# Adapter, up, expert and gate weights multiplied together on chip, one matrix per batch, and a new order of the engines' work

## The chip, the core and the metric

The kernel runs on one core of a Trainium2 chip. The metric is device time in microseconds (us), lower is better. TensorE (PE) multiplies, VectorE (DVE), ScalarE (ACT) and GpSimd (POOL) work on SBUF, and SyncE (SP) issues most of the transfers.

## The reference

The input is x of 4 batches x 256 tokens x 256 features. Layer 0 is paged attention (8 heads, 4 key/value groups, heads of 32, window 128), then an int8 linear layer. Layer 1 is a linear layer with one of 8 low-rank adapters per batch, then a feed-forward part. The half that the change touches:

```python
    def _L1_cond_ref(x, W, A, Bm, scalings, adapter_idx):
        H = jnp.einsum('btd,od->bto', x, W)
        A_b = A[adapter_idx]
        B_b = Bm[adapter_idx]
        s_b = scalings[adapter_idx]
        xa = jnp.einsum('btd,brd->btr', x, A_b)
        delta = jnp.einsum('btr,bor->bto', xa, B_b)
        delta = jax.lax.stop_gradient(delta * s_b[:, None, None])
        return H + delta

    def _L1_ffn_ref(x, W_up, W_down, W_gate, W_expert):
        logits = jnp.einsum('bsd,ed->bse', x, W_gate)
        routing_weights, selected_experts = jax.lax.top_k(logits, TOP_K)
        shared_out = jnp.einsum('bsd,od->bso', jax.nn.relu(jnp.einsum('bsd,od->bso', x, W_up)), W_down)
        rw = jax.nn.softmax(routing_weights, axis=-1)
        expert_out = jnp.einsum('bsd,do->bso', x, W_expert)
        moe_out = jnp.sum(rw, axis=-1, keepdims=True) * expert_out
        return shared_out + moe_out
    x = x + _L0_ffn_ref(_L0_cond_ref(x, ..., itok_Bx257_0_4111, itok_B_37_3939), L0_ffn_weight, L0_ffn_bias)
    x = x + _L1_ffn_ref(_L1_cond_ref(x, ..., itok_B_0_6), L1_ffn_W_up, L1_ffn_W_down, L1_ffn_W_gate, L1_ffn_W_expert)
```

## The kernel before

The 1024 tokens are 8 tiles of 128 tokens, two per batch b; a tile has the number n or m. Everything is float32 but the rounded integers (bfloat16). Each engine has its own program, written out by hand as a list of calls; calls on different engines wait for each other by counting semaphores (`dve_x1`, `act_pT` and so on), and the order of the calls in each list is the order in which the engine works.

In front of the tiles stands a part on all batches: products for keys, values and queries, a search for the rows of the cache on VectorE, normalising and rotating (`query_step`, and `rotate_scale_q` on GpSimd for batches 2 and 3), the 12 `gather` transfers of GpSimd, rounding of the integer weight (`int_weight` on VectorE, its transposes on TensorE), and `adapter(b)`: TensorE forms the low-rank product A^T B scaled for batch b, ScalarE copies it to `w_eff` (`adapter_part`), and GpSimd adds the weight W (`adapted_weight`). Fourteen products that nothing reads (`keep_busy`) stand in TensorE's list there.

Then each tile passes these steps, interleaved over the tiles. TensorE `scores(n)` into four banks of PSUM; ScalarE and VectorE `fold` the two halves of a band of 256 keys into 128; VectorE `maximum`; ScalarE `exps` (eight exponentials of 128x128, in two halves); VectorE `normalise`; TensorE `turn_probs` (8 transposes); ScalarE `turned_probs` copies them; GpSimd `older` masks a second copy; TensorE `attend`; ScalarE `attended`; TensorE `output`; VectorE `quantise`; TensorE `turn_rounded`, ScalarE `turned_rounded`; TensorE `int_product`; VectorE `residual` gives x1; TensorE `turn_x1`, ScalarE `turned_x1` (tile x1T, on k_raw); TensorE `adapted` (h from x1T and w_eff), ScalarE `adapted` copies h (hT, on k_sq); TensorE `up` and `expert` (the expert's 256 columns and the 8 logits) from hT; ScalarE `up` (relu); VectorE `gate_in`, ScalarE `gate`, VectorE `gated`; TensorE `shared`; VectorE `finished`; SyncE stores.

TensorE's products and transposes all come from two helper lines, L1075 (`mm`) and L1078 (`turn`). One float32 product shows as two MATMUL records in the trace. The four banks of ps_scores hold one tile's scores; ps_turn (2 banks), ps_a and ps_b hold everything else.

Of the kernel before, what the change touches and what calls it, by code (L numbers as in the profile page):

```python
# [77 lines left out]
W_O, W_1, W_UP, W_DOWN, W_EXP, W_GATE = (k * D for k in range(6))  # L78
W_REST = W_GATE + N_EXP
# [4 lines left out]
L_A, L_B, L_S, NLORA = 0, D, 2 * D, 2 * D + 1  # L84


def build(nc, x, x_turned, k_blocks, v_blocks, w_qkv_in, w_rest_in, w_int, lora, ints, floats, consts, out):
    with ExitStack() as ctx:
# [14 lines left out]
        ps_a = ctx.enter_context(nc.psum_tensor("ps_a", [P, 512], F32))  # L103
        ps_b = ctx.enter_context(nc.psum_tensor("ps_b", [P, 512], F32))
# [21 lines left out]
        w_eff = sb("w_eff", [P, B, DC, D])  # L126
# [56 lines left out]
        def view(t, pattern, **dims):  # L183
# [31 lines left out]
        hT = view(k_sq, "(r c t) -> p r c t", r=2, c=DC)  # L215
# [28 lines left out]
            sem("dve_sel"), sem("act_sel"), sem("pe_eff"), sem("act_eff"), sem("pool_eff"))  # L244
        dve_wscale, dve_wround, pe_wi, act_wi = sem("dve_wscale"), sem("dve_wround"), sem("pe_wi"), sem("act_wi")
# [8 lines left out]
        pe_x1T, act_x1T, pe_h, act_h, pe_u, act_u = (  # L254
            sem("pe_x1T"), sem("act_x1T"), sem("pe_h"), sem("act_h"), sem("pe_u"), sem("act_u"))
# [21 lines left out]
        def _(sp):  # L277
# [1247 lines left out]
```

## Time and profile before

Three runs gave 139.73, 139.60 and 138.56 us, median 139.6. The profiled execution took 138.58 us, of which its span is 136.8 us and 1.78 us lie around it.

| engine | busy us | share of the span | instructions |
|---|---|---|---|
| TensorE | 107.1 | 78% | 780 |
| VectorE | 105.7 | 77% | 244 |
| ScalarE | 84.0 | 61% | 264 |
| GpSimd | 58.8 | 43% | 68 |

Of the chain of work that ended last, 44% of the span is VectorE and 39% TensorE. TensorE's granted clock was 0.938 of full speed on average. Transfers moved 9.97 MB; between 7 and 14 us, where the weights come in, the page has 322 and 367 GB/s. Busy is the union of an engine's instructions; a busy share under 100% on the engine that bounds a stage is waiting, and the chain and the timeline say for what.

### The profile page before, as it was taken

The page shows a single profiled execution, that of the slowest core. Times are in us where ns is not written, and L with a number is a line of the kernel's source. Part 1 is how long each engine was busy: PE and PEld are TensorE (multiplying, and loading weights), DVE is VectorE, ACT ScalarE, POOL GpSimd, SP SyncE. Part 2 cuts the span into 40 slices and gives each one's busy share as a digit, 9 for nine tenths or more (in the row PEclk, how much of TensorE's full clock was granted, in tenths as well). Part 3 has the DMA queues.
Part 4 walks back from the last instruction along what each step waited for, and adds up shares of the span by engine and source line. Part 5 has one row for each costly group of instructions (what it writes and reads, how often), then busy time and mean ns, then how long its engine had stood idle before and what let it go on. Part 6 is the DMA issues. An engine that isn't in the chain of part 4 may idle for free.

```text
span 136.8 us, 2412 instructions
## 1 busy us (share of the span) xinstructions
PE 107.1 (78%) x780; PEld 83.2 (61%) x780; DVE 105.7 (77%) x244; ACT 84.0 (61%) x264; POOL 58.8 (43%) x68
## 2 busy tenths in 40 slices
PE   0039999953996650997881999999798999999990
PEld 0037888832883430845640677695596688699980
DVE  0179999999999879948999594889988676774543
ACT  2018497799207799559992249959576884423330
POOL 7048629200478889799696190009003303300000
PEclk9999999999999975579997579999999999999999
DMA  0799919965033221000010000000020000020112
GB/s 23 185 322 367 167 23 300 360 199 162 25 95 115 79 77 38 5 0 0 0 38 0 5 0 2 0 5 0 0 69 14 0 0 0 5 77 0 45 34 77
DMA packets 9616, 9.97 MB, mean 73 GB/s; under 512 B 1304, under 2 KB 8252, under 8 KB 9532
## 3 DMA queue, kind: packets, MB, share of 16 engines
q1 hardware_dynamic: 7320, 6.41, 14.5%
q0 software_dynamic: 704, 2.16, 6.5%
q10 hardware_dynamic: 1580, 1.25, 3.5%
q8 instruction: 6, 0.10, 0.3%
q14 instruction: 6, 0.05, 0.1%
HBM read 7.13 MB, written 2.69 MB: 72 GB/s over the span
## 4 chain that ended last, share of the span: by engine, by line
DVE 44%; PE 39%; ACT 6%; DMA 4%; issue 3%; SPq 1%; ACTq 0%; DVEq 0%
PE ps_turn L1075 10%; PE ps_b L1075 9%; DVE probs L934 8%; PE ps_a L1075 8%; PE ps_turn L1078 6%; ACT probs L572 5%; DMA ints_bc<-in_ints 4%; PE ps_scores L1075 4%; DVE var L828 2%; DVE folded L920 2%; DVE rot_b L851 2%; DVE rot_a L854 2%; DVE rot_a L853 2%; DVE neg_max L927 2%; ACT folded L562 1%
## 5 line engine op out<-in xcount | busy, mean ns | idle before, releaser
L572 ACT ACTIVATE probs<-folded,neg_max 128x128 f32<-128x128 f32 x64 | 24.9, 398 | 0.0
L412 POOL TENSOR_SCALAR_AFFINE_SELECT turned<-turned 128x1024 f32<-128x1024 f32 x8 | 9.4, 1180 | 34.0 <-ACT turned L580 34.0
L1075 PE MATMUL ps_scores<-w_qkv,xT 128*128 128x256 f32 x48 | 12.6, 422 | 9.1 <-DMA xT<-in_x_turned 9.1
L378 POOL DMA_INDIRECT kv<-kv_rows,idx x12 | 11.8, 986 | 13.8 <-DMA kv_rows<-kv_new 10.7
L934 DVE TENSOR_TENSOR probs<-probs,rden 128x1024 f32<-128x1024 f32 x8 | 16.4, 2048 | 0.3
L1075 PEld LDWEIGHTS ps_scores<-w_qkv,xT 128*128 128x128 f32 x48 | 10.1, 214 | 10.6 <-issue 9.0
L1078 PE MATMUL ps_turn<-cst,probs 128*128 128x128 f32 x64 | 10.2, 313 | 7.0 <-DVE probs L934 7.0
L1078 PEld LDWEIGHTS ps_turn<-cst,probs 128*128 128x128 f32 x64 | 8.5, 161 | 9.2 <-issue 8.0
L580 ACT COPY turned<-ps_turn 128x1024 f32<-128x1024 f32 x8 | 8.1, 1015 | 7.9 <-PE ps_turn L1078 7.9
L920 DVE COPY_PREDICATED folded<-cst,ps_scores 128x512 f32<-128x512 uint32 x16 | 11.1, 727 | 2.1 <-ACT folded L562 2.1
L572 ACT ACTIVATION_READ_ACCUMULATOR probs<-folded,neg_max 128x1 f32 x64 | 12.6, 196 | 0.0
L562 ACT COPY folded<-ps_scores 128x512 f32<-128x512 f32 x16 | 9.0, 592 | 3.2 <-PE ps_scores L1075 3.1
L1075 PE MATMUL ps_scores<-kT,qT 32*128 32x256 f32 x128 | 10.0, 432 | 0.3 <-ACT kT L507 0.3
L927 DVE TENSOR_REDUCE neg_max<-folded 128x8 f32<-128x1024 f32 x8 | 9.7, 1218 | 0.2
L1075 PE MATMUL ps_scores<-w_qkv 128*128 128x256 f32 x28 | 6.4, 382 | 2.1 <-ACT w_eff L532 2.1
L1075 PEld LDWEIGHTS ps_scores<-kT,qT 32*128 32x128 f32 x128 | 7.0, 206 | 1.1 <-issue 0.6
L1075 PEld LDWEIGHTS ps_scores<-w_qkv 128*128 128x128 f32 x28 | 5.2, 190 | 3.1 <-issue 2.5
L1075 PE MATMUL ps_turn<-k_raw,w_eff 128*128 128x128 f32 x48 | 6.5, 279 | 0.0
L1075 PEld LDWEIGHTS ps_turn<-k_raw,w_eff 128*128 128x128 f32 x48 | 6.0, 191 | 0.9 <-ACT k_sq L608 0.4
L1075 PE MATMUL ps_b<-w_rest,kv_new 128*128 128x256 f32 x20 | 5.4, 391 | 0.5 <-ACT kv_new L587 0.5
L1075 PE MATMUL ps_scores<-penalty,ones 1*128 1x512 bf16 x32 | 3.4, 411 | 2.9 <-DVE folded L920 2.9
L420 POOL TENSOR_TENSOR w_eff<-w_eff,w_rest 128x512 f32<-128x512 f32 x4 | 5.0, 1272 | 0.0
(257 smaller groups left out, 275.1 us busy)
## 6 DMA issues: line engine op xcount, KB each, us to landing
xT<-in_x_turned SPq DMA_DIRECT2D x4, 256.0 KB, 6.5
x_tok<-in_x SPq DMA_DIRECT2D x1, 1024.0 KB, 5.4
w_rest<-in_w_rest SPq DMA_DIRECT2D x1, 776.0 KB, 7.3
out_x<-xT SPq DMA_DIRECT2D x3, 256.0 KB, 2.1
kv_rows<-turned ACTq DMA_DIRECT2D x2, 288.0 KB
w_qkv<-in_w_qkv ACTq DMA_DIRECT2D x1, 512.0 KB, 5.7
w_rest<-in_w_rest SPq DMA_DIRECT2D x1, 512.0 KB, 8.0
kv_rows<-kv_new SPq DMA_DIRECT2D x1, 512.0 KB, 5.8
```

What stands on the lines that cost most here:

```text
L378: pool.indirect_dma_start(out=kv[:, b, c, :], out_offset=None, in_=kv_rows[:, :], in_offset=bass.IndirectOffsetOnAxis(ap=idx[:, c, b:b + 1 ...
L412: pool.affine_select(pT_old[:, m % 2, :, :], pT_all[:, m % 2, :, :], pattern=[[0, H], [-1, P]], compare_op=ALU.is_gt, fill=0.0, base=0, ch ...
L420: pool.tensor_tensor(w_eff[:, b, :, :], w_eff[:, b, :, :], w_rest[:, :, W_1:W_1 + D], ALU.add).then_inc(pool_eff, 1)
L562: nc.scalar.copy(folded[:, n % 2, 4 * k:4 * k + 4, :], ps_scores[:, 2 * k:2 * k + 2, :].rearrange("p g (i k) -> p (g i) k", i=GS)[:, :, P: ...
L572: nc.scalar.activation(probs[:, n % 2, h, :], folded[:, n % 2, h, :], ACT.Exp, bias=neg_max[:, n % 2, h:h + 1], accum_out=den[:, n % 2, h: ...
L580: nc.scalar.copy(pT_all[:, m % 2, :, :].rearrange("p h t -> p (h t)"), ps_turn[:, :, :].rearrange("p k t -> p (k t)")).then_inc(act_pT, 1)
L828: link(dve.tensor_reduce(var[:, seg], sq[:, tiles, :].rearrange("p n (h d) -> p (n h) d", d=HD), AX.X, ALU.add))
L920: dve.copy_predicated(folded[:, n % 2, 4 * k:4 * k + 4, :], cst[:, C_OLD:C_OLD + P].bitcast(U32).unsqueeze(1).to_broadcast([P, H // 2, P]) ...
L927: dve.tensor_reduce(neg_max[:, n % 2, :], folded[:, n % 2, :, :], AX.X, ALU.max, negate=True).then_inc(dve_max, 1)
L934: dve.tensor_tensor(probs[:, q, :, :], probs[:, q, :, :], rden[:, q, :].unsqueeze(2).to_broadcast([P, H, P]), ALU.mult).then_inc(dve_probs, 1)
L1075: return nc.tensor.matmul(out_, lhsT, rhs, start=start, stop=stop)
L1078: return nc.tensor.transpose(out_, in_, ident)
```

## The change

The algebra is regrouped. `adapted` computed h = x1 (W + A B)^T for every tile and `up`, `expert` and the logits read h. Now W and B are first multiplied with the three weights that read h (`projected_weight`, `projected_adapters`: w_proj of 256 x 520 and b_proj of 128 x 520), `adapter(b, pair)` multiplies the selected A of batch b with b_proj (512 columns; the 8 gate columns apart in `adapted_gates`), GpSimd adds w_proj (`adapted_weight`, 1040 elements per partition where it was 512), and `up` and `expert` read x1T and the sum w_comp. TensorE's `adapted`, ScalarE's copy of h, and `keep_busy` are gone. The weights are packed anew: the first transfer of w_rest has 904 columns (was 512), the second 512 (was 776), and the transfer of the adapters has 257 columns (was 513). All lists of calls are in a new order.

```diff
-W_O, W_1, W_UP, W_DOWN, W_EXP, W_GATE = (k * D for k in range(6))
-W_REST = W_GATE + N_EXP
+W_1, W_B, W_UP, W_EXP, W_GATE = 0, D, D + P, 2 * D + P, 3 * D + P
+W_O, W_DOWN = W_GATE + N_EXP, W_GATE + N_EXP + D
+W_REST = W_DOWN + D
+
+X_EXP, X_GATE, W_X = D, 2 * D, 2 * D + N_EXP
...
-        w_eff = sb("w_eff", [P, B, DC, D])
+        b_proj = sb("b_proj", [P, W_X])
+        w_proj = sb("w_proj", [P, DC, W_X])
+        w_comp = sb("w_comp", [P, B, DC, W_X])
...
                 pool.wait_ge(act_eff, b + 1)
-                pool.wait_ge(wrest_in[0], 16)
-                pool.tensor_tensor(w_eff[:, b, :, :], w_eff[:, b, :, :], w_rest[:, :, W_1:W_1 + D],
+                pool.wait_ge(act_ww, 2)
+                pool.wait_ge(act_gates, 1)
+                pool.tensor_tensor(w_comp[:, b, :, :], w_comp[:, b, :, :], w_proj[:, :, :],
                                    ALU.add).then_inc(pool_eff, 1)
...
-            def adapted(m, bank):
-                act.wait_ge(pe_h, m + 1)
-                if m >= 4:
                     act.wait_ge(pe_u, m - 3)
                     act.wait_ge(pe_expert, m - 3)
-                nc.scalar.copy(tokens(hT, m), bank[:, 0:D].rearrange("p (c t) -> p c t", c=DC)).then_inc(act_h, 1)
+                nc.scalar.copy(tokens(x1T, m), bank[:, 0:D].rearrange("p (c t) -> p c t", c=DC)).then_inc(act_x1T, 1)
...
-            queries(0, bT1)
+            projected_adapters()
+            projected_weight()
+            adapter_part(0, spare_pair)
             root_q()
-            keys(0, bT0)
+            adapter_part(1, score_pair[0])
+            queries(0, bA)
             nc.scalar.activation(exp_ahead[:, :], cst[:, 0:1], ACT.Exp)
+            keys(0, bB)
+            adapter_part(2, turn_pair)
+            adapted_gates()
             fold(0, 0)
             fold(0, 1)
+            queries(1, bT0)
             int_weight()
-            queries(1, bT1)
-            keys(1, bT0)
+            keys(1, bT1)
             fold(1, 0)
             fold(1, 1)
             exps(0, 0, H // 2)
             exps(0, H // 2, H)
+            queries(2, bB)
             fold(2, 0)
             fold(2, 1)
             exps(1, 0, H // 2)
+            turned_probs(0)
             exps(1, H // 2, H)
...
+            def projected_adapters():
+
+                pe.wait_ge(wrest_in[0], 16)
+                for c in range(DC):
+                    mm(bB, w_rest[:, c, W_B:W_B + P], w_rest[:, c, W_UP:W_GATE], start=(c == 0), stop=(c == DC - 1))
+                for c in range(DC):
+                    mm(bA[:, 0:N_EXP], w_rest[:, c, W_B:W_B + P], w_rest[:, c, W_GATE:W_GATE + N_EXP],
+                       start=(c == 0), stop=(c == DC - 1))
+                for d in range(DC):
+                    for c in range(DC):
+                        last = mm(bA[:, (d + 1) * N_EXP:(d + 2) * N_EXP], w_rest[:, c, W_1 + d * P:W_1 + (d + 1) * P],
+                                  w_rest[:, c, W_GATE:W_GATE + N_EXP], start=(c == 0), stop=(c == DC - 1))
+                last.then_inc(pe_ww, 1)
+
+            def projected_weight():
+
+                for d in range(DC):
+                    for c in range(DC):
+                        last = mm(turn_pair[:, d, :], w_rest[:, c, W_1 + d * P:W_1 + (d + 1) * P],
+                                  w_rest[:, c, W_UP:W_GATE], start=(c == 0), stop=(c == DC - 1))
+                last.then_inc(pe_ww, 1)
...
-                for c in range(DC):
-                    last = mm(eff_bank[b][:, c * D:(c + 1) * D], a_sel[:, b, c * P:(c + 1) * P],
-                              lora_sb[:, L_B:L_B + D])
+                pe.wait_ge(act_ww, 1)
+                for d in range(DC):
+                    last = mm(pair[:, d, :], a_sel[:, b, d * P:(d + 1) * P], b_proj[:, 0:X_GATE])
                 last.then_inc(pe_eff, 1)
...
-            pe.wait_ge(act_eff, 2)
-            keep_busy(6)
-            queries(0, bT1)
-            keep_busy(8)
-            pe.wait_ge(act_eff, 4)
-            int_weight()
-            keys(0, bT0)
+            pe.wait_ge(act_q, 2)
+            projected_adapters()
+            pe.wait_ge(dve_rid, 1)
+            projected_weight()
+            pe.wait_ge(act_ww, 1)
+            adapter(0, spare_pair)
+            pe.wait_ge(act_q, 4)
+            adapter(1, score_pair[0])
+            pe.wait_ge(act_eff, 1)
+            queries(0, bA)
+            pe.wait_ge(act_ww, 2)
+            adapter(2, turn_pair)
+            keys(0, bB)
+            pe.wait_ge(act_qT, 1)
+            adapted_gates()
+            pe.wait_ge(act_eff, 2)
             pe.wait_ge(act_kv, 8)
-            pe.wait_ge(act_q, 4)
             scores(0)
```

The first place is VectorE's list between the queries of batch 0 and the first fold. Before, `int_weight` (w_max to w_i) stands ahead of the queries' variance:

```order
L859 TENSOR_TENSOR q_sq<-rot_a,rstd 128x512
L894 TENSOR_REDUCE w_max<-w_i 128x2
L895 TENSOR_SCALAR w_scale<-w_max 128x2
L898 RECIPROCAL w_inv<-w_scale 128x2
L900 TENSOR_SCALAR w_i<-w_i,w_inv 128x256 x2
L902 TENSOR_SCALAR w_i<-w_i 128x512
L828 TENSOR_REDUCE var<-q_sq 128x48
```

Now:

```order
L870 TENSOR_TENSOR rot_a<-rot_a,rot_b 128x512
L875 TENSOR_TENSOR q_sq<-rot_a,rstd 128x512
L910 TENSOR_REDUCE w_max<-w_i 128x2
L911 TENSOR_SCALAR w_scale<-w_max 128x2
L914 RECIPROCAL w_inv<-w_scale 128x2
L916 TENSOR_SCALAR w_i<-w_i,w_inv 128x256 x2
L918 TENSOR_SCALAR w_i<-w_i 128x512
L936 COPY_PREDICATED folded<-cst,ps_scores 128x512 x2
```

The five instructions have moved behind `query_step(1)`, directly ahead of the first fold. The second place is GpSimd's list behind the first gathers. Before (kv is written by a gather, v_diff by `value_step`, rot_b to q_sq by `rotate_scale_q`, turned by `older`):

```order
L378 DMA kv<-kv_rows,idx 128x256 x8
L404 TENSOR_TENSOR v_diff<-kv 128x256 x2
L378 DMA kv<-kv_rows,idx 128x256 x3
L391 TENSOR_TENSOR rot_b<-q_raw,sin_q 128x16x16 x2
L393 TENSOR_TENSOR rot_a<-q_raw,cos_q 128x512
```

Now:

```order
L383 DMA kv<-kv_rows,idx 128x256 x6
L409 TENSOR_TENSOR v_diff<-kv 128x256
L396 TENSOR_TENSOR rot_b<-q_raw,sin_q 128x16x16 x2
L398 TENSOR_TENSOR rot_a<-q_raw,cos_q 128x512
L400 TENSOR_TENSOR rot_a<-rot_a,rot_b 128x512
L403 TENSOR_TENSOR q_sq<-rot_a,rstd 128x512
L409 TENSOR_TENSOR v_diff<-kv 128x256
L383 DMA kv<-kv_rows,idx 128x256 x3
```

The rotation of batch 2 has moved ahead of five gathers. The third place is the middle of GpSimd's list, now (x_tok is written by `bias`, w_comp by `adapted_weight`):

```order
L383 DMA kv<-kv_rows,idx 128x256 x2
L426 TENSOR_TENSOR w_comp<-w_comp,w_proj 128x1040
L417 AFFINE_SELECT turned<-turned 128x1024
L409 TENSOR_TENSOR v_diff<-kv 128x256
L417 AFFINE_SELECT turned<-turned 128x1024
L376 TENSOR_TENSOR x_tok<-x_tok,row_bc 128x1024
L409 TENSOR_TENSOR v_diff<-kv 128x256
L426 TENSOR_TENSOR w_comp<-w_comp,w_proj 128x1040
L417 AFFINE_SELECT turned<-turned 128x1024 x2
L426 TENSOR_TENSOR w_comp<-w_comp,w_proj 128x1040 x2
```

Before, the pieces between the gathers and the end were these:

```order
L371 TENSOR_TENSOR x_tok<-x_tok,row_bc 128x1024
L412 AFFINE_SELECT turned<-turned 128x1024
L420 TENSOR_TENSOR w_eff<-w_eff,w_rest 128x512
L404 TENSOR_TENSOR v_diff<-kv 128x256
L412 AFFINE_SELECT turned<-turned 128x1024
L371 TENSOR_TENSOR x_tok<-x_tok,row_bc 128x1024
L412 AFFINE_SELECT turned<-turned 128x1024
L420 TENSOR_TENSOR w_eff<-w_eff,w_rest 128x512 x2
L412 AFFINE_SELECT turned<-turned 128x1024 x3
L420 TENSOR_TENSOR w_eff<-w_eff,w_rest 128x512
```

The first `bias` has moved ahead of `older(0)`, and the four additions of the weight are twice as long and lie between other `older` calls.

## Rows read from the trace of the kernel before

**Rows 1.** Busy time of each engine by stretch (instructions), TensorE's clock, DMA share, GB/s
```profile
core 0: us, PE busy (x) PEld busy (x) DVE busy (x) ACT busy (x) POOL busy (x), PEclk, DMA share, GB/s
30.20:44.30 14.10, 10.80 (x68) 8.48 (x67) 13.48 (x34) 7.30 (x16) 6.86 (x7) 1.00 0.35 97
44.30:75.10 30.80, 19.48 (x184) 13.24 (x184) 27.20 (x35) 24.53 (x89) 25.97 (x25) 0.81 0.09 27
75.10:133.65 58.55, 57.13 (x441) 44.85 (x441) 42.20 (x116) 34.64 (x127) 11.65 (x9) 0.95 0.05 15
```
**Rows 2.** Chain that ended last: start, us, what, records of the trace
```profile
86.29 1.19 PE ps_scores L1075 x20
105.95 1.07 PE ps_a L1075 x16
113.24 0.87 PE ps_turn L1078 x8
120.39 0.89 PE ps_a L1075 x4
121.50 0.89 PE ps_turn L1075 x8
124.15 0.22 PE ps_turn L1078 x2
```
**Rows 3.** Timeline of the front: start, us, engine, line, operation, out<-in, shapes
```profile
13.25 0.73 PE L1075 MATMUL ps_turn<-v_diag,in_row 128*128 128x4 f32 x6
29.54 0.60 ACT L494 COPY q_raw<-ps_b 128x512 f32<-128x512 f32 x1
35.72 0.68 DVE L894 TENSOR_REDUCE w_max<-w_i 128x2 f32<-128x512 f32 x1
37.95 1.75 DVE L828 TENSOR_REDUCE var<-q_sq 128x48 f32<-128x1536 f32 x1
40.31 0.45 DVE L836 RECIPROCAL rstd<-std 128x48 f32<-128x48 f32 x1
44.34 1.35 DVE L920 COPY_PREDICATED folded<-cst,ps_scores 128x512 f32<-128x512 uint32 x2
```
**Rows 4.** Timeline: a rotation on GpSimd, and what VectorE does beside it
```profile
50.82 1.41 POOL L391 TENSOR_TENSOR rot_b<-q_raw,sin_q 128x256 f32<-128x256 f32 x2
51.58 2.96 DVE L934 TENSOR_TENSOR probs<-probs,rden 128x1024 f32<-128x1024 f32 x1
52.20 1.25 POOL L393 TENSOR_TENSOR rot_a<-q_raw,cos_q 128x512 f32<-128x512 f32 x1
53.53 2.15 POOL L395 TENSOR_TENSOR rot_a<-rot_a,rot_b 128x512 f32<-128x512 f32 x1
60.84 1.27 DVE L912 TENSOR_SCALAR penalty<-iota,j_min 128x128 bf16<-128x128 f32 x1
```
**Rows 5.** Timeline: four instructions of GpSimd, and `normalise(3)` on VectorE
```profile
68.58 2.38 POOL L371 TENSOR_TENSOR x_tok<-x_tok,row_bc 128x1024 f32<-128x1024 f32 x1
70.09 4.90 DVE L934 TENSOR_TENSOR probs<-probs,rden 128x1024 f32<-128x1024 f32 x1
70.90 1.10 POOL L412 TENSOR_SCALAR_AFFINE_SELECT turned<-turned 128x1024 f32<-128x1024 f32 x1
71.96 1.26 POOL L420 TENSOR_TENSOR w_eff<-w_eff,w_rest 128x512 f32<-128x512 f32 x1
73.18 0.72 POOL L404 TENSOR_TENSOR v_diff<-kv 128x256 f32<-128x256 f32 x1
```
**Rows 6.** Timeline: `normalise` alone, and two of VectorE's beside two additions of GpSimd
```profile
86.08 1.23 DVE L934 TENSOR_TENSOR probs<-probs,rden 128x1024 f32<-128x1024 f32 x1
93.48 2.51 POOL L420 TENSOR_TENSOR w_eff<-w_eff,w_rest 128x512 f32<-128x512 f32 x2
93.81 0.96 DVE L969 TENSOR_TENSOR top_d<-top 128x2 f32<-128x2 f32 x1
94.92 2.15 DVE L934 TENSOR_TENSOR probs<-probs,rden 128x1024 f32<-128x1024 f32 x1
```

More of the change, by code:

```diff
@@ L994, in _ @@
             query_step(1)
+            int_weight()
             fold(0, 0)
@@ new lines, in _ @@
+            quantise(5, bA)
+            gate_in(3, bB)
+            normalise(7)
+            residual(4, bA)
+            gated(3, bB)
+            finished(3, bA)
+            residual(5, bB)
+            quantise(6, bT1)
+            quantise(7, bT0)
+            gate_in(4, bT1)
+            residual(6, bA)
+            residual(7, bT0)
+            gate_in(5, bB)
+            gated(4, bT1)
+            finished(4, bT0)
+            gated(5, bB)
+            gate_in(6, bA)
+            finished(5, bT0)
@@ L1157, in int_weight @@
                 last.then_inc(pe_wi, 1)
-            def keep_busy(count):
-                for _ in range(count):
-                    mm(bS0[:, 0:D], w_qkv[:, 0, 0:P], w_qkv[:, 0, 0:D])
             def scores(n):
@@ L1327, in _ @@
-            pe.wait_ge(act_yT, 2)
-            int_product(1, bT0)
-            pe.wait_ge(dve_x1, 1)
-            adapted(0, bA)
-            pe.wait_ge(act_x1T, 1)
-            output(2, bT1)
-            pe.wait_ge(act_h, 1)
-            up(0, bA)
+            pe.wait_ge(dve_x1, 1)
+            turn_x1(0, bB)
+            pe.wait_ge(act_oT, 3)
+            output(2, bA)
+            pe.wait_ge(act_pT, 4)
+            turn_rounded(1, bT1)
+            pe.wait_ge(act_x1T, 1)
+            queries(3, bB)
@@ L1355, in _ @@
-            pe.wait_ge(dve_out, 1)
-            up(1, bA)
-            pe.wait_ge(dve_yround, 4)
-            expert(1, bB)
-            pe.wait_ge(act_pT, 5)
-            turn_rounded(3, bT0)
+            attend(3, bT0)
+            pe.wait_ge(dve_moe, 1)
+            expert(1, bB)
+            shared(0, bT1)
+            pe.wait_ge(dve_x1, 3)
+            output(3, bA)
+            pe.wait_ge(act_oT, 4)
+            up(1, bT0)
+            scores(7)
+            pe.wait_ge(dve_yround, 4)
+            turn_rounded(3, bA)
@@ L1422, in _ @@
-            turn_x1(5, bA)
-            pe.wait_ge(act_oT, 8)
-            output(7, bB)
+            pe.wait_ge(act_x1T, 4)
+            expert(3, bB)
+            pe.wait_ge(dve_out, 3)
+            attend(6, bT0)
+            pe.wait_ge(dve_yround, 6)
+            turn_rounded(5, bA)
+            pe.wait_ge(dve_moe, 3)
+            up(3, bT1)
+            pe.wait_ge(act_yT, 6)
+            int_product(4, bA)
+            pe.wait_ge(act_oT, 7)
+            pe.wait_ge(act_u, 4)
+            turn_probs(7)
@@ new lines, in _ @@
+            pe.wait_ge(dve_x1, 5)
+            shared(3, bA)
+            pe.wait_ge(dve_moe, 4)
+            int_product(5, bB)
+            pe.wait_ge(act_pT, 8)
+            turn_x1(4, bT0)
+            output(6, bT1)
+            pe.wait_ge(act_x1T, 5)
+            attend(7, bT0)
+            pe.wait_ge(dve_x1, 6)
+            up(4, bB)
+            pe.wait_ge(act_oT, 8)
+            output(7, bT0)
+            pe.wait_ge(dve_out, 4)
+            turn_rounded(6, bA)
+            pe.wait_ge(act_u, 5)
```

487 lines of the change are left out of this document (211 added, 276 removed).

## The prediction, made blind

> **What bounds the kernel now.** I read the table by stretch first [rows 1], then the chain that ended last [rows 2], then the timeline of the places where the order changes [rows 3 to 6]. The table shows three stages. Up to 44.3 us the front is VectorE's: 13.48 of 14.10 us busy before the first fold, TensorE has room. From 44.3 to 75.1 nobody is full: VectorE 27.2, ScalarE 24.5, GpSimd 26.0 and TensorE 19.5 of 30.8 us, TensorE at a clock of 0.81; here the attention of the first tiles goes round from engine to engine, and its latency bounds. From 75.1 to 133.65 TensorE is busy 57.13 of 58.55 us: it is the bound, and the other engines have slack (VectorE 42.2). 3.15 us of last addition and store follow up to the span's end at 136.8.
>
> **What goes, in the last stage.** `adapted` is 8 records for a tile, 0.89 us [rows 2], and all 8 tiles of it lie after 75.1: 7.1 us. I count TensorE's work from `turn_probs(3)` to the end in both lists. Prices are from [rows 2]: turn_probs 0.87, attend 1.07, scores 1.19, a product of 256 columns in four records 0.89 (output, up with its 8 short ones, expert, shared), a pair 0.22 (turn_rounded, turn_x1, int_product). Before: 5 turn_probs, 6 attend, 2 scores, 6 output, 8 each of up, expert, shared and adapted, 23 pairs and one keys (0.33): 4.35 + 6.42 + 2.38 + 5.34 + 28.48 + 5.06 + 0.33 = 52.4 us. It took 58.5, a factor of 1.12. Now: 5, 5, 2, 6, 8 each of three, 22 pairs, keys and queries (0.77): 4.35 + 5.35 + 2.38 + 5.34 + 21.36 + 4.84 + 0.77 = 44.4 us, times 1.12 = 49.7. So this stage is shorter by 8.8 us. ScalarE's copies of h go too (256 elements, under 0.4 us a tile by the 0.60 for 512 in [rows 3]); ScalarE has slack there, so nothing is booked for them but that the factor should hold.
>
> **What comes, in the front.** TensorE starts `projected_adapters` when q_raw(1) is copied, 30.1 [rows 3]. Its two products of 512 columns cost four records of 0.44 (twice the 0.22 of a 256-column record): 1.75. Its six small ones are 12 records; six such took 0.73 [rows 3], so 1.4. `projected_weight`, four products of 512: 3.5. Each `adapter(b)` is two: 1.75. That puts the ends at 33.3, 36.8, and adapter(0) and adapter(1) at 38.6 and 40.3; ScalarE's copy of 512 elements takes 0.60 [rows 3], one of 1024 about 1.0, so it has w_proj at 38.0 and adapter 0 at 39.7, and only then `root_q`. The square root that VectorE's `inverse` of batches 1 to 3 waits for comes at about 40.0. Before it was 40.3 [rows 3]. So VectorE, which has lost int_weight ahead of this point (2.3 us, from 35.72 to the variance at 37.95 [rows 3]), waits those 2.3 us away: nothing is won by moving it. From 40.0 the query step takes 4.1 as before (40.31 to 44.34), and int_weight now stands ahead of the first fold: 44.1 + 2.3 = 46.4. The scores are late as well: queries, adapter(2) 1.75, keys, adapted_gates (16 small records, 1.9) bring scores(0) to 45.5 to 46.8 and ScalarE's fold, behind the exponential's table load, adapter_part(2) and the gates, to 47.5. Fourteen `keep_busy` products go; they cost nothing since TensorE waits there.
>
> **The shared port.** The term that decides is this one. `rotate_scale_q(2)` on GpSimd is now released by the same query step, and starts at 44.2, beside int_weight. In [rows 4] VectorE's normalise, issued at 51.58 into a rotation, took 2.96 us where alone it takes 1.23 [rows 6]: it stood until 53.45, the end of L393, and went in at the gap where GpSimd waits for its own result. A `TENSOR_SCALAR` of 128x128 took 1.27 in the same way. Reductions and folds out of PSUM show no such effect. int_weight has three or four `TENSOR_SCALAR` from SBUF to SBUF. Walking them against L391, L393 (2.66 us together), L395 (1.34), L398 (1.05): reduction to 44.8, w_i held to about 47, then the second half held behind L395 or L398. The end is 49.5 to 51; I take 50.0. Lower bound 47.5 (nothing held; then ScalarE's fold decides), upper 51.5. The first fold starts 5.7 us later than 44.34.
>
> **The middle.** From there I walk the new lists with durations of the rows: exps(0) starts at 54.0, normalise(0) ends at 59.1, normalise(1) at 67.1 (exps(1) has its second half behind turned_probs(0), and rotate(3) is beside it), normalise(2) at 71.4, normalise(3) at 80.0, where before normalise(0) ended at 54.5 [rows 4] and normalise(3) at 75.0 [rows 5]. The new order loses with exps(1), but wins back what [rows 5] show: normalise(3) was issued at 70.09 and stood 4.90 us, through bias, older, adapted_weight and value_step, until GpSimd was done at 73.90. Now bias(0) comes before older(0) and is over by 58. So turn_probs(3) starts at 80.1, where it was 75.1: +5.0. With the last stage: 5.0 - 8.8 = -3.8 us.
>
> **The port again, in the last stage.** An `adapted_weight` took 1.27 us for 512 elements (half of 2.51, [rows 6]); 1040 make it 2.58. Three places matter. Normalise(4) is due at 81.6, adapted_weight(0) at 81.3, with older(3) and value_step(2) right behind (2.6 + 1.1 + 0.7): VectorE stands until 85.7, turn_probs(4) comes at 86.9 where TensorE was ready at 84.1, +2.8. gate_in(2) falls into adapted_weight(2), 2.3 us, with maximum(7) queued behind it on VectorE and so exps(7) on ScalarE: +2.3. In exchange the losses of the old order go, 0.8 and 0.9 us at 93.81 and 94.92 [rows 6]: -1.7. Third, residual(1) adds two SBUF tiles of 128x256 and is issued within 0.3 us of the start of older(4), behind which bias(1), value_step(3) and adapted_weight(1) follow without a wait. I book nothing there, it is the second rival.
>
> Whether a standing VectorE instruction gets in between two of GpSimd's is the open point: the 128x1024 one did not at 70.9, 72.0 and 73.2 [rows 5] nor at 52.2 [rows 4]; top_d, of 128x2, did at 94.7 [rows 6]. The Trainium skill (SBUF — State Buffer, "Who interferes with whom") says that issue order decides which of the two blocks, and that the winner has the pair for its whole instruction. By that rule a waiting VectorE instruction is next as soon as GpSimd's current one ends; normalise(4) would then stand until 83.9, TensorE would lose 1.0 instead of 2.8, and the sum below would be 1.8 lower. The trace agrees on the blocking (2.96 and 4.90 against 1.23) and disagrees on the turn: in [rows 5] it waited through three more instructions. I go by the row.
>
> **Transfers.** The first part of w_rest is 392 columns longer and the adapters' half as long, some 0.26 MB more, 0.8 us at the 322 to 367 GB/s there. It is wanted at 30.1. What hides it is VectorE's front chain, which is 13.48 of 14.10 us busy on work that is on the chip by then; if that cover were gone, 0.8 us. Nothing booked.
>
> **Sum.** 5.7 - 0.7 (middle) - 8.8 + 2.8 + 2.3 - 1.7 = -0.4 us on a span of 136.8: 136.4, and 138.2 us with 1.78 around it, against the profiled execution's 138.58. The median of the three runs is 139.6, 1.0 above it. I forecast for the median 139.0.
>
> **The rivals.** First: the port costs little, because the two engines happen to miss each other (an offset of 0.3 us decides at normalise(4)), the rotation doesn't hold int_weight, or GpSimd yields after each instruction. For: the first VectorE instruction at each place needs to be only slightly earlier; top_d got in. Against: [rows 4, 5]. Without 2.8 and 2.3 the sum is -5.5, so 134; without the 2.5 in the front too, 131.5. Second, the slower side: residual(1) is held through older(4), bias(1), value_step(3) and adapted_weight(1), 1.1 + 2.4 + 0.7 + 2.6 less 0.3 = 6.5 us. TensorE's list has turn_rounded(2) behind a wait for x1 of tile 1, and nothing to do meanwhile. It decides if residual(1) is issued after older(4) has started and a 128x256 instruction behaves as the 128x1024 did: -0.4 + 6.5, so 145. For: normalise(4) is 1.15 (transposes) + 1.05 (copy) ahead of older(4), and 1.3 (quantise) + 0.7 (fold) + 0.5 ahead of that addition, so they meet. Against: it is small, and can be early. Third: TensorE's stage isn't TensorE's any more. VectorE has 43 us of its own after 80.0 where TensorE has 44.4; if waits don't overlap the factor is 1.2 instead of 1.12, +3.5, so 142.5.
>
> **How the numbers follow.** Forecast as summed, between 136.5 and 141.5: 0.42. First rival: 0.26. Second and third together: 0.32. A measurement of this kernel tells about 1% from no change, so 138.2 to 141.0 is "same". The forecast's own band gives 0.12 faster, 0.25 same, 0.05 slower; the first rival 0.26 faster; the others 0.30 slower and 0.02 same. Together 0.38, 0.27, 0.35. The range of 8 in 10 runs from 133.5 (most of the first rival) to 145 (the second).
>
> **What would show it.** Right: the first fold of VectorE near 50, w_i instructions of int_weight at over twice their 0.3 us; turn_probs(3) near 80 and TensorE busy over 90% from there to an end that is some 50 us later; one normalise above 3 us beside adapted_weight(0). Wrong: first fold at 47.5 or before (the port term), turn_probs(3) before 77 (the middle), a residual of 4 us or more at tile 1 (second rival), TensorE's busy share under 85% in the last stage without a held instruction (third).

## The result, and the profile after

The changed kernel takes 144.6 us (median of 4 runs, 144.5 to 145.2), the kernel before 139.7. The comparison, the ratio of its time to that of the kernel before, is 1.039, 95% interval 1.032 to 1.046: slower. I had forecast 139.0; the measured time lies just inside the range that ended at 145. The profiled execution took 145.2 us, its span is 143.5. Executions of one program differ by up to 7 us here, with TensorE's granted clock, so comparisons are between the fast runs of either kernel and can differ from a quotient of medians, and the reasons are read from stretches of the profiles.

TensorE is busy for longer with less work (112.6 us against 107.1); VectorE has 108.4 against 105.7, GpSimd 63.8 against 58.8. The table by stretch, cut at the first fold (52.94) and at `turn_probs(3)` (84.58), is the answer to [rows 1]; columns as there:

```profile
30.20:44.30 14.10, 14.09 (x31) 7.52 (x32) 7.67 (x19) 4.84 (x11) 6.78 (x7) 0.67 0.33 96
44.30:52.94 8.64, 6.66 (x53) 4.60 (x51) 8.01 (x15) 6.13 (x12) 4.08 (x5) 1.00 0.00 0
52.94:84.58 31.64, 25.12 (x206) 16.03 (x207) 25.19 (x39) 25.78 (x99) 18.84 (x17) 0.78 0.06 18
84.58:140.30 55.72, 49.66 (x363) 38.31 (x363) 44.68 (x112) 30.44 (x109) 19.69 (x13) 0.94 0.06 20
```

In the first row the roles are exchanged: TensorE is busy throughout (14.09 where it had 10.80), at a clock of 0.67, and VectorE has 7.67 of 14.10 us where it had 13.48. TensorE's timeline there:

```profile
22.57 3.62 PE L1091 MATMUL ps_scores<-w_qkv,xT 128*128 128x256 f32 x16
30.21 6.14 PE L1091 MATMUL ps_spare<-w_rest 128*128 128x512 f32 x16 [4.03 <-ACT q_raw L500]
36.21 5.37 PE L1091 MATMUL ps_turn<-w_rest 128*128 128x512 f32 x8
41.41 1.88 PE L1091 MATMUL ps_spare<-b_proj,a_sel 128*128 128x512 f32 x4
```

After 4.03 us without work the clock is half. The table by stretch shows for how long:

```profile
30.21:36.20 5.99, 5.99 (x16) 3.93 (x17) 5.75 (x16) 2.12 (x5) 0.71 (x1) 0.50 0.33 94
36.20:39.00 2.80, 2.80 (x5) 1.25 (x6) 1.91 (x4) 0.73 (x3) 2.19 (x3) 0.50 0.22 64
39.00:41.40 2.40, 2.40 (x6) 1.01 (x5) 0.00 (x0) 0.00 (x0) 1.79 (x3) 0.87 0.39 111
```

`projected_adapters` and `projected_weight` are 6.14 and 5.37 us instead of the 3.15 and 3.5 of the forecast. Behind them stand adapter(0), its copy and the root, so VectorE gets the root at 44.59, having waited 6.45 us (VectorE's timeline, then GpSimd's beside it):

```profile
44.59 0.45 DVE L852 RECIPROCAL rstd<-std 128x48 f32<-128x48 f32 x1 [6.45 <-ACT std L548]
...
48.54 0.68 DVE L910 TENSOR_REDUCE w_max<-w_i 128x2 f32<-128x512 f32 x1
...
49.69 1.86 DVE L916 TENSOR_SCALAR w_i<-w_i,w_inv 128x256 f32<-128x256 f32 x2
51.58 1.44 DVE L918 TENSOR_SCALAR w_i<-w_i 128x512 f32<-128x512 f32 x1
52.94 1.33 DVE L936 COPY_PREDICATED folded<-cst,ps_scores 128x512 f32<-128x512 uint32 x2
```
```profile
48.70 1.43 POOL L396 TENSOR_TENSOR rot_b<-q_raw,sin_q 128x256 f32<-128x256 f32 x2 [4.88 <-DVE q_sq L875]
50.08 1.32 POOL L398 TENSOR_TENSOR rot_a<-q_raw,cos_q 128x512 f32<-128x512 f32 x1
51.48 1.26 POOL L400 TENSOR_TENSOR rot_a<-rot_a,rot_b 128x512 f32<-128x512 f32 x1
52.82 1.11 POOL L403 TENSOR_TENSOR q_sq<-rot_a,rstd 128x512 f32<-128x512 f32 x1
```

Second place, tile 0's residual (VectorE's, GpSimd's and TensorE's timeline):

```profile
84.87 4.20 DVE L978 TENSOR_TENSOR xT<-kv_new,x_tok 128x256 f32<-128x256 f32 x1
...
89.21 1.52 DVE L950 TENSOR_TENSOR probs<-probs,rden 128x1024 f32<-128x1024 f32 x1
```
```profile
84.19 1.06 POOL L383 DMA_INDIRECT kv<-kv_rows,idx  x1 [0.30 <-issue]
85.28 2.39 POOL L426 TENSOR_TENSOR w_comp<-w_comp,w_proj 128x1040 f32<-128x1040 f32 x1
87.61 1.09 POOL L417 TENSOR_SCALAR_AFFINE_SELECT turned<-turned 128x1024 f32<-128x1024 f32 x1
88.67 0.98 POOL L409 TENSOR_TENSOR v_diff<-kv 128x256 f32<-128x256 f32 x1
```
```profile
84.58 1.06 PE L1094 MATMUL ps_turn<-cst,probs 128*128 128x128 f32 x8 [1.01 <-DVE probs L950]
89.21 0.66 PE L1094 MATMUL ps_spare<-cst,xT 128*128 128x128 f32 x2 [3.56 <-DVE xT L978]
89.66 1.91 PE L1091 MATMUL ps_spare<-w_rest,kv_new 128*128 128x256 f32 x4
```

A 128x256 addition stands 4.20 us, through two instructions of GpSimd and to the start of a third. It was issued at 84.87, 0.41 us ahead of the first of them (85.28), while GpSimd was at a gather. TensorE waits 3.56 us for it, and then four records that cost 0.89 in [rows 2] take 1.91: the clock is 0.50 there too (the first of these two rows; by the second all is back):

```profile
89.21:92.00 2.79, 2.79 (x9) 2.32 (x10) 1.90 (x2) 0.37 (x1) 0.43 (x1) 0.50 0.00 0
...
99.20:140.30 41.10, 39.16 (x300) 29.38 (x292) 32.64 (x97) 24.26 (x95) 11.03 (x7) 1.00 0.06 20
```

The third place is gate_in(2), VectorE's timeline, in the first of two additions that GpSimd runs from 113.78 on:

```profile
114.11 2.08 DVE L985 TENSOR_TENSOR top_d<-top 128x2 f32<-128x2 f32 x1
```

The three stages, in us (first fold; first fold to `turn_probs(3)`; from there to the span's end):

| profile | to first fold | middle | last stage | span |
|---|---|---|---|---|
| before | 44.3 | 30.8 | 61.7 | 136.8 |
| forecast | 50.0 | 30.1 | 56.3 | 136.4 |
| after | 52.9 | 31.6 | 58.9 | 143.5 |

So the forecast was missed by 2.9 in the front, 1.5 in the middle and 2.6 in the last stage.

### The profile page after: what moved, and what is told of

It reads as the page before. It is cut to its first block, busy times and chain, and to the rows that moved or that the text cites. A ratio compares the mean times of both kernels' runs of the same rounds, so it can differ in the third digit from the quotient of the medians.

```text
span 143.5 us, 2292 instructions
## 1 busy us (share of the span) xinstructions
PE 112.6 (78%) x728; PEld 80.9 (56%) x728; DVE 108.4 (76%) x244; ACT 84.8 (59%) x261; POOL 63.8 (44%) x68
## 4 chain that ended last, share of the span: by engine, by line
PE 43%; DVE 30%; ACT 14%; DMA 4%; issue 4%; ACTq 1%; SPq 1%; DVEq 0%
PE ps_spare L1091 17%; PE ps_turn L1091 13%; PE ps_turn L1094 7%; DMA ints_bc<-in_ints 4%; PE ps_scores L1091 4%; DVE neg_max L943 3%; DVE xT L978 3%; ACT probs L595 3%; PE ps_spare L1094 3%; ACT turned L529 3%; DVE folded L936 2%; DVE penalty L928 2%; DVE top_d L985 2%; DVE probs L950 2%; DVE w_i L916 1%
## 5 line engine op out<-in xcount | busy, mean ns | idle before, releaser
L950 DVE TENSOR_TENSOR probs<-probs,rden 128x1024 f32<-128x1024 f32 x8 | 10.7, 1335 | 0.3
L426 POOL TENSOR_TENSOR w_comp<-w_comp,w_proj 128x1040 f32<-128x1040 f32 x4 | 9.7, 2445 | 0.0
L1091 PE MATMUL ps_spare<-w_rest 128*128 128x8 f32 (+1 forms) x16 | 6.1, 537 | 4.0 <-ACT q_raw L500 4.0
L1091 PEld LDWEIGHTS ps_scores<-kT,qT 32*128 32x128 f32 x128 | 7.8, 230 | 0.8
L978 DVE TENSOR_TENSOR xT<-kv_new,x_tok 128x256 f32<-128x256 f32 x8 | 7.6, 947 | 0.3
L1091 PEld LDWEIGHTS ps_spare<-w_rest 128*128 128x128 f32 x16 | 4.0, 332 | 6.5 <-ACT q_raw L500 4.4
L1091 PE MATMUL ps_spare<-w_rest,kv_new 128*128 128x256 f32 x20 | 6.2, 438 | 0.9 <-ACT kv_new L610 0.8
L1091 PE MATMUL ps_spare<-b_proj,a_sel 128*128 128x8 f32 (+1 forms) x24 | 6.2, 391 | 0.0
```

Source lines behind the costliest of these rows:

```text
L426: pool.tensor_tensor(w_comp[:, b, :, :], w_comp[:, b, :, :], w_proj[:, :, :], ALU.add).then_inc(pool_eff, 1)
L950: dve.tensor_tensor(probs[:, q, :, :], probs[:, q, :, :], rden[:, q, :].unsqueeze(2).to_broadcast([P, H, P]), ALU.mult).then_inc(dve_probs, 1)
L978: dve.tensor_tensor(x1[:, m % 4, :], z_tok[:, q, :], x_bias[:, m, :], ALU.add).then_inc(dve_x1, 1)
L1091: return nc.tensor.matmul(out_, lhsT, rhs, start=start, stop=stop)
```

## The experiments

Theory: the front is late since TensorE, idle from 26.2 to 30.2 and then at half clock, makes the new products late; the last stage gives its saving back since GpSimd's longer additions hold VectorE. Rivals: `int_weight` in front of the first fold is the loss; the order of GpSimd's rotation is; TensorE paces the last stage and held instructions are only symptoms.

### The front

**before_no_busy**: the kernel before without its unread products.

```diff
             pe.wait_ge(act_eff, 2)
-            keep_busy(6)
             queries(0, bT1)
-            keep_busy(8)
```

> The kernel before without its fourteen unread products. The prediction put their worth at nothing. Theory 1, the clock: without them TensorE is idle from 31.4 to 41 us but for short pieces, the clock falls, and integer weight, keys and first scores run at 1.2 GHz: the first fold comes 0.5 to 1.5 us later and the time rises by 0.5 to 2 us over 139.7. Rival: VectorE bounds the front, so nothing moves, 139.7 within 0.5.

Comparison 1.015 (1.005 to 1.025), but the medians of all runs side by side are equal, 138.5 and 138.5. The first fold, expected 0.5 to 1.5 us later, stays at 44.38, since VectorE paces that front. From 36.0 to 60.0 TensorE's clock is 0.50, where it was 1.00 and then 0.67. TensorE's timeline, where `queries(0)` took 0.60 before:

```profile
35.96 1.09 PE L1078 MATMUL ps_turn<-cst,q_sq 128*128 128x128 f32 x4 [4.55 <-DVE q_sq L859]
```

`turn_probs(3)` starts 0.7 us later (75.86) and the span is 136.5 us against 136.8. So a cost of removing `keep_busy` alone is between nothing and 2%, and it does not make the loss of the changed kernel.

**busy_gap**: the changed kernel with nine unread products in the idle stretch.

```diff
             pe.wait_ge(act_q, 2)
+            pe.wait_ge(dve_rid, 1)
+            for _ in range(9):
+                mm(bT0[:, 0:D], w_qkv[:, 0, 0:P], w_qkv[:, 0, 0:D])
             projected_adapters()
```

> The changed kernel with nine products that nothing reads (128x128 by 256 columns, 3.9 us) put into TensorE's idle stretch of 4.0 us between the last product for q and the first product of the weights. Theory 1, the clock: the idle stretch let TensorE's granted clock fall to 1.2 GHz, so that 16 records then took 6.14 us and 8 records 5.37 us. With the stretch filled the clock stays at 2.4 GHz there, the two groups take about 3.2 and 3.5 us, ScalarE's root for the queries comes 4.5 us earlier than 44.24, the first fold of VectorE at 48.5 instead of 52.9, and the time falls by 3 to 5 us, to 140 to 141.5. Rival, the port alone: the front's delay is absorbed behind waits for GpSimd's port, and the time stays within 1 us of 144.6.

Comparison 0.998 (0.993 to 1.002), where the changed kernel has 1.039. By medians it is 140.1 against 138.5, 1.6 us slower than the kernel before, where the changed kernel was 4.9 slower. The same 24 records, TensorE's timeline:

```profile
32.69 3.12 PE L1091 MATMUL ps_spare<-w_rest 128*128 128x512 f32 x16
35.66 3.68 PE L1091 MATMUL ps_turn<-w_rest 128*128 128x512 f32 x8
```

6.80 us instead of 11.51. In this profile everything ahead of the products is already some 2 us late, so its first fold (51.61) says little; busy_sums below has one without that delay. The last stage is 58.9 as in after: the fill acts on the front alone.

**proj_first**: no unread work; `projected_weight`, whose inputs are on the chip, goes ahead of `projected_adapters` into the idle stretch (ScalarE's two copies change places too, and the counts that are waited for follow; those lines are left out here).

```diff
-            pe.wait_ge(act_q, 2)
-            projected_adapters()
             pe.wait_ge(dve_rid, 1)
+            pe.wait_ge(wrest_in[0], 16)
             projected_weight()
+            pe.wait_ge(act_q, 2)
+            projected_adapters()
```

> The changed kernel with projected_weight (real work, 3.5 us, needing only the transferred weights) ahead of projected_adapters, in TensorE's idle stretch of 4.0 us; everything else stands. Theory 1: no fall of the clock, and 3.5 us of products off the path to root_q: the root comes 3.5 us (slack) plus 1.5 to 4.5 us (clock) earlier than in after_again, the first fold 4 to 7 us earlier, time down by 4 to 6 us. Theory 2 (GpSimd's port decides, front delays are absorbed): down by under 2 us.

Comparison 1.013 (1.007 to 1.018); both groups at full clock (3.60 and 3.22 us), the first fold at 48.86.

**int_early**: `int_weight` back ahead of the variance on VectorE.

```diff
+            int_weight()
             variance(q_sq, slice(U, NT), q_seg[1])
             outside_sequence(0)
             query_step(1)
-            int_weight()
             fold(0, 0)
```

> The changed kernel with VectorE's int_weight back in its old place, ahead of the queries' variance, where VectorE now idles 6.45 us for the root. Theory: the 2.3 us of it plus about 2 us in which it stands behind the rotation on GpSimd leave the path; the first fold is then bound by ScalarE's fold of the scores at 50.45 and comes at 51.0 instead of 52.9, and the integer weight's transposes on TensorE no longer stand in front of scores(1); the time falls by 2 to 4 us. If the front isn't what costs the time, under 1 us.

Comparison 0.980 (0.961 to 0.999). VectorE's timeline: the same instructions alone, in the time in which VectorE waited anyway, and the first fold, now released by ScalarE:

```profile
36.91 0.62 DVE L916 TENSOR_SCALAR w_i<-w_i,w_inv 128x256 f32<-128x256 f32 x2
37.56 0.43 DVE L918 TENSOR_SCALAR w_i<-w_i 128x512 f32<-128x512 f32 x1
...
47.81 1.36 DVE L936 COPY_PREDICATED folded<-cst,ps_scores 128x512 f32<-128x512 uint32 x2 [1.34 <-ACT folded L585]
```

The first fold is 5.1 us earlier than in after (3.2 earlier than the 51.0 expected). 3.3 of these lie ahead of the root (41.33 for 44.59), where the clock had fallen for a shorter time (the two groups took 4.72 and 3.68 us); the rest, 1.9 (6.5 for 8.4 us from the root to the fold), is the edit's. The middle is 28.1 instead of 31.6: in TensorE's list the transposes of w_i stand ahead of keys(1) and scores(1), and no longer keep them waiting. How much of the 3.5 us that is stays open, since both_short and both_sums below, with the same edit, have a middle of 30.2.

**both**: proj_first and int_early together.

> proj_first together with int_weight back in its old place on VectorE. The front is as early as before's or nearly so, with the first fold at 45 to 46, and TensorE's last stage has 8 us less work: 131 to 134 us, 4 to 6% faster than before. If the collisions on the port in the last stage decide, 135 to 138.

Comparison 0.978 (0.972 to 0.984), faster than before, by some 2%; first fold 46.10, middle 28.3, last stage 58.4, span 132.8.

**rot_late**: rotate_scale_q(2) behind the gathers of batch 2, as before the change.

```diff
             value_step(0)
-            rotate_scale_q(2)
             value_step(1)
...
             gather(2, 2)
+            rotate_scale_q(2)
```

> The changed kernel with GpSimd's rotation of batch 2 behind the gathers of batch 2 (4.5 us later), so that it no longer runs beside VectorE's int_weight. The collision theory: int_weight takes 2.3 instead of 4.4 us, the first fold comes 2 us earlier, time down by 1 to 2.5 us unless queries(2) then comes too late. Idle-stretch theory alone: no change of the front, within 1 us.

Its comparison is 1.006 (1.002 to 1.011), but its profile has the first fold at 52.96 as in after, a span of 142.4 and a w_i instruction of 3.27 us: the rotation now starts at 50.11, still beside `int_weight`, so the hold moved and did not go (9.5 us from the root to the fold, 8.4 in after). Its runs spread from 137.8 to 145.1, and its median is 3.0 us above the kernel before. So this run does not part the two; that w_i is held beside the rotation is shown by int_early, where the same instructions take 0.62 and 0.43 us.

### The last stage

**pool_short**: the four additions take 256 elements per partition instead of 1040; the rest of the sum is left out, so the output is another one.

```diff
-                pool.tensor_tensor(w_comp[:, b, :, :], w_comp[:, b, :, :], w_proj[:, :, :],
+                pool.tensor_tensor(w_comp[:, b, :, 0:P], w_comp[:, b, :, 0:P], w_proj[:, :, 0:P],
```

> The changed kernel with the four additions on GpSimd cut from 1040 to 256 elements per partition (the rest of the weights is left without its added part, so the output is another one). Each addition takes 0.65 instead of 2.4 us of the port that GpSimd shares with VectorE. Theory 2, the port in the last stage: residual(0), 4.20 us long beside adapted_weight(0), shrinks to about 2.4, top_d at 114.1 from 2.08 to under 1, and the time falls by 3 us or more. Theory 1, the clock in the front: the port is the smaller part, 1 to 2.5 us, and the front is unchanged with the first fold at 52.9.

Span 133.7. Its first fold came earlier (50.67, with the 16 records at 4.67 us, the clock again), but the stage that the edit touches is plain: the last one takes 51.8 instead of 58.9 us. Tile 0's residual is 0.81 us, gate_in(2)'s top_d 0.42. So 7.1 us of that stage belong to the length of GpSimd's additions, with what follows from the waits, and TensorE alone does not pace it while they stand.

**after_sums**: all the work kept; only the places of the additions in GpSimd's list differ.

```diff
             older(1)
+            adapted_weight(0)
+            adapted_weight(1)
             gather(3, 0)
...
-            adapted_weight(0)
             older(3)
...
             value_step(3)
-            adapted_weight(1)
+            adapted_weight(2)
             older(5)
             older(6)
-            adapted_weight(2)
             adapted_weight(3)
```

> Only GpSimd's list of the changed kernel differs: the additions of batches 0 and 1 stand behind older(1), where GpSimd has 3.5 us of idle time and VectorE works mostly out of PSUM, and those of batches 2 and 3 one place apart instead of back to back. Port theory: residual(0) takes under 1.5 us instead of 4.20, the top_d of 2.08 us falls under 1.2, and the stretch from residual(0)'s start to the end shrinks from 58.6 to about 54 to 55 us: span 139 to 140, ratio to the kernel before about 1.01. Rival (TensorE is what paces the last stage, and a held VectorE instruction is only a symptom): residual(0) gets short, the stretch stays 58 and the span stays at 143. Second rival (the gathers of batch 3, 4.8 us later in GpSimd's list, are late for keys(3)): span 144 to 147.

Comparison 0.997 (0.991 to 1.004), profiled span 134.4, lower than any theory had it. The stages are 49.3, 31.9 and 53.2. The last is the expected gain (58.9 to 53.2), and it comes from tile 0's residual alone: gate_in(2)'s top_d, expected under 1.2 us, still takes 2.07. But the first stage is 3.6 us shorter too, where nothing was edited, and TensorE's timeline shows why:

```profile
30.23 3.22 PE L1091 MATMUL ps_spare<-w_rest 128*128 128x512 f32 x16 [2.99 <-ACT q_raw L500]
33.30 3.68 PE L1091 MATMUL ps_turn<-w_rest 128*128 128x512 f32 x8
```

Here the clock stayed full after an idle time of 2.99 us. Whether the edit does that was open, so three kernels ran side by side on one chip.

**after_third** (the changed kernel), **after_sums_2** (after_sums), **busy_sums** (after_sums with the fill of busy_gap):

> The changed kernel, unchanged, on one chip with the two that follow. If the clock's fall at 30.2 us belongs to the program: 143 to 145 us and a first fold at 53 again. If it falls in some executions only: runs of about 140 (first fold near 49.3) beside runs of about 144, as after_sums had runs of 136.1 to 137.8 beside 141.7.

> after_sums again. If moving the additions is worth what the stretch behind residual(0) shows, its fastest runs are 4 us under the fastest of after_third, and its slowest about 4 us under the slowest. If the 9 us of the first profile were the edit's: all runs under 138.

> after_sums with nine products that nothing reads in TensorE's idle stretch behind the queries, 26 to 30 us. If the idle stretch is what lets the clock fall: no run with the first fold near 53, runs at 135 to 137 and none above 139. If the clock falls for another reason: the same spread as after_sums_2, 136 to 142.

Medians 143.5, 139.7 and 136.7 us, the kernel before 139.5 on that chip. The lowest and highest runs fall in step, 141.2 and 144.9, 137.6 and 141.8, 135.6 and 139.3. So with six runs of each the order of the additions gives 3.7 us and the fill 3.0, and the 9 us of the first profile were the order plus the clock. busy_sums has a comparison of 0.983 (0.973 to 0.994). A run of it at 139.3 was above the 139 that I had set; its mean clock is 0.95, as in the runs at 136.7, so what made it slow is not shown. after_sums_2 shows a case between (TensorE's timeline; the first fold came at 50.88), and VectorE's timeline shows tile 0's residual not held, as in busy_sums:

```profile
30.25 4.91 PE L1091 MATMUL ps_spare<-w_rest 128*128 128x512 f32 x16 [3.50 <-ACT q_raw L500]
...
83.44 0.43 DVE L978 TENSOR_TENSOR xT<-kv_new,x_tok 128x256 f32<-128x256 f32 x1
```

The new order is not free. VectorE's timeline of busy_sums has normalise(3), ahead of `turn_probs(3)`, held beside a gather's instruction and an `older` on GpSimd (78.46 to 80.57), which the two additions ahead of them now make later, and top_d as long as ever:

```profile
78.87 2.78 DVE L950 TENSOR_TENSOR probs<-probs,rden 128x1024 f32<-128x1024 f32 x1
...
105.63 2.08 DVE L985 TENSOR_TENSOR top_d<-top 128x2 f32<-128x2 f32 x1
```

Alone that normalise takes 1.23 us, as it does in after_sums; in after_sums_2 and both_sums it takes 2.77 and 2.76. That is part of the reason why the last stage wins 5.7 us and the medians only 3.7; the rest is not shown.

Unchanged, the kernel had run a second time on another chip as **after_again**:

> The changed kernel unaltered, beside the next three on one chip, since clock and times of the front differ from one set of runs to another. Both theories: slower than before by 2 to 4%. Theory 1 (clock): TensorE's clock is 1.2 GHz in the first products after the idle stretch, and how long it stays there sets the run's time. If the slowdown is gone here, the first measurement held a condition of its chip that the explanation has to name.

It gave 1.040 (1.035 to 1.045), and after_third 1.026 (1.014 to 1.038); both profiles have the clock at half from 30.1 and a first fold at 52.97 and 52.74.

busy_sums has neither the idle stretch nor the held residual. The table by stretch of its last stage, against the fourth row of the first table:

```profile
81.80:131.80 50.00, 47.66 (x363) 36.04 (x363) 40.60 (x112) 29.58 (x105) 16.68 (x12) 1.00 0.07 22
```

The same 363 records in 50.0 us instead of 55.7, at a clock of 1.00, TensorE busy 95%: now TensorE paces nearly all of it.

**both_sums** and **both_short**: the order of additions, and the short additions, on top of both.

> The same order of GpSimd's additions on the kernel with projected_weight ahead of projected_adapters and int_weight ahead of the variance (span 132.8). Port theory: the stretch behind residual(0)'s start goes from 58.1 to about 54, span 129, ratio to the kernel before 0.945 to 0.955. Rival (TensorE paces): span 132 to 133, ratio 0.975. Gathers late: 134 to 137.

> Measures the price of the additions on top of the two repairs of the front. The four additions take only the first 128 columns of each chunk (256 elements per partition instead of 1040), so the sum of the weights is incomplete and the output differs. If the port's loss of the last stage adds to that of the front: span 132.8 - 6.8 = 126, ratio about 0.925. If TensorE, which is at 44 us of work behind residual(0), takes over as the bound: the stretch from residual(0) stays above 54 us and the span above 129.

both_sums gives 132.3 us and a comparison of 0.961 (0.949 to 0.973), the best version with all the work, span 129.2 as expected. both_short has a span of 127.5 where 126 was expected. What the better order leaves in the last stage is 53.1 - 51.8 = 1.3 us. The middle of both versions is 30.2 where both has 28.3; in both_short nothing was edited that runs there. Its clock from 55.0 to 60.0 and from 60.0 to 65.0 is 0.50 and 0.85, where both has 0.57 and 1.00, so a middle is read to within some 2 us only.

| profile | to first fold | middle | last stage | span |
|---|---|---|---|---|
| after, after_again, after_third | 52.9, 53.0, 52.7 | 31.6, 31.7, 31.6 | 58.9, 58.9, 58.9 | 143.5, 143.5, 143.2 |
| int_early | 47.8 | 28.1 | 58.1 | 134.0 |
| proj_first | 48.9 | 30.7 | 58.6 | 138.1 |
| both | 46.1 | 28.3 | 58.4 | 132.8 |
| after_sums, after_sums_2 | 49.3, 50.9 | 31.9, 32.3 | 53.2, 53.1 | 134.4, 136.3 |
| busy_sums | 49.3 | 32.5 | 53.2 | 135.0 |
| both_sums | 45.9 | 30.2 | 53.1 | 129.2 |
| pool_short, both_short | 50.7, 45.5 | 31.2, 30.2 | 51.8, 51.8 | 133.7, 127.5 |

## Why the prediction was wrong

The direction was wrong: I had forecast 139.0, a little faster than before, and it is 5 us slower. Two steps of the prediction failed, and one rival came in.

**The front, the step that failed first.** "Its two products of 512 columns cost four records of 0.44" and "`projected_weight`, four products of 512: 3.5" price TensorE at 2.4 GHz. The new list leaves it idle for 4.0 us directly ahead of the products, and the products then stand on the path to the root, at 1.2 GHz: 11.51 us instead of 6.65. I had the idle stretch in hand: before, eight records of the adapters' products lay in it (TensorE's timeline of the kernel before), and I priced neither their absence nor the clock.

```profile
26.01 1.89 PE L1075 MATMUL ps_turn<-lora_sb,a_sel 128*128 128x256 f32 x8
29.31 1.10 PE L1075 MATMUL ps_a<-lora_sb,a_sel 128*128 128x256 f32 x4 [1.41 <-ACT q_raw L494]
```

"Fourteen `keep_busy` products go; they cost nothing" is another matter: they stood from 33.5 on, behind this stretch, and the first fold does not move without them (before_no_busy). At full clock the working holds: busy_sums has the two groups at 3.22 and 3.68, VectorE's root at 39.88 (forecast 40.0) and the first fold at 49.32 (forecast 50.0). The failed term is worth 3.6 us in the profiles (52.94 - 49.32), and 3.0 to 3.3 us by the medians of runs with and without the fill.

**`int_weight` beside the rotation.** Right in kind, w_i instructions at 1.86 and 1.44 us where alone they take 0.62 and 0.43 (int_early). The block lasts 4.4 us, not the 5.9 of the sum. Right too that moving it wins nothing: VectorE waited the freed time away. At full clock 9.4 us lie from the root to the first fold with it between (39.88 to 49.32, busy_sums) and 5.7 without (40.20 to 45.91, both_sums).

**The middle.** Forecast 30.1, measured 31.6, mis-sized by 1.5 and in sign (before 30.8). I had not priced that TensorE's transposes of w_i hold keys(1) and scores(1): they started at 53.17, and with int_weight early the middle is 28.1 to 30.2. A `penalty` held for 2.04 us beside bias(0), at 58.69, adds to it (in the chain).

**The saving of the last stage.** The sum had 61.7 - 8.8 for the work that goes and -1.7 for the old order's losses, 51.2 without the new holds. With the short additions the stage is 51.8, so the saving is real and was sized well. That it came out so near has some luck in it: the factor of 1.12 was taken from a stage that ran at a clock of 0.95, and busy_sums has 1.00.

**The port in the last stage, the second step that failed.** The terms 2.8 and 2.3 booked 5.1 us of new holds; 58.9 - 51.8 = 7.1 are there. gate_in(2) was right in its length (top_d 2.08 for 2.3), but of all that stays when the residual is free, top_d's hold with it, only 1.3 us reach the end (53.1 - 51.8). Normalise(4) was not held by adapted_weight(0): it took 1.52. The residual ahead of it on VectorE met that addition instead: 3.8 us more than its 0.43. After TensorE's 3.56 us of waiting the clock was at half again (89.21 to 92.00), which no term had; the order that avoids the hold wins 5.7 in this stage. To ask only for normalise was the wrong question where a shorter instruction is issued just ahead.

**The rivals.** The second had the mechanism (a residual of 128x256 held as long as the 128x1024 one had been) and nearly the time, 145, but at residual(1) and for 6.5 us; it was residual(0), 4.2 us, and the rest of the time came from the clock. That its sum came within 0.5 us of the result is luck. The first, that the port costs little, is refuted by pool_short. The third needs TensorE busy under 85% in the last stage without a held instruction; it was 89% with one.

**The rule that was weighed.** The Trainium skill (SBUF — State Buffer, "Who interferes with whom") says that issue order decides which of the two blocks, and that the winner has the pair for its whole instruction. I read from it that the waiting instruction is next as soon as the current one ends. For top_d that holds: issued at 114.11, it is over at 116.19, within 0.05 us of the end of half the two additions (113.78 + 4.75 / 2). For tile 0's residual it does not: by issue order it was ahead of the addition (84.87 against 85.28), and if the addition is taken as first, its turn would come at 87.61; the trace has it at 88.6 (4.20 less its own 0.43), one instruction later. As in [rows 5], an instruction of some size stood through more than one boundary, and the 128x2 one did not.

**What stays open.** Why the residual lost to an addition that started after it, passed 87.61 and went in at 88.6 was not tried. Nor is it settled what makes the clock fall in one execution and not in another: the same TensorE list gave 3.22, 4.67, 4.91, 4.97 and 6.14 us for the same 16 records.

## What to carry to other kernels

Before you price new TensorE work, look at what the engine does directly ahead of it: four us of idle time doubled what followed here, so fill the gap with work that is wanted and whose inputs are there (projected_weight here) rather than delete what fills it. When an addition on GpSimd gets longer, walk every SBUF-to-SBUF instruction of VectorE that can meet it, the short ones too, and look for a place where VectorE mostly reads PSUM. Cutting the profile at the same two or three events in every variant tells which stage an edit acts on, even where the whole time wanders by several us.

## What the runs showed of the hardware

After idle times of 4.03 us (26.2 to 30.2) and 3.56 us (85.6 to 89.2) TensorE ran at 0.50 of its clock although it was busy without a gap, for nearly 9 us in the first case (30.21 to 39.00). In the same place of the same list the 16 records took 3.22 us after an idle time of 2.99, 4.97 after 3.13 (rot_late), 4.91 after 3.50 and 4.67 after 3.88, so the length of the gap alone does not order them. That one late VectorE instruction is paid twice, in waiting and in a slower TensorE afterwards, I had not expected: of the 5.7 us that the last stage wins without it, 3.8 are the hold, and the clock of 0.50 and 0.72 from 89.2 to 96.0 accounts for the rest (an estimate: 1.4 and 1.1 us of clock lost in 2.79 and 4.00 us).

A gather's instruction on GpSimd, 0.94 to 1.06 us elsewhere, took 1.75 us (from 80.73) and 1.92 us (from 82.78) in busy_sums beside normalise on VectorE; both_sums has the same two times.
